# Unread TensorE products in two waits of a Mamba2-and-FFN layer

## What was changed

Three products of `mask` with itself are put ahead of the dt products, into the bank that the gate uses later, and two ahead of the transposes of `x1`, into the bank of the token transposes. Nothing reads what they write.

```diff
+        def unread(dst, n):
+            for _ in range(n):
+                nc.tensor.matmul(dst[:, :], mask[:, 0:P], mask[:, :], start=True, stop=True)
+
+        pe.wait_ge(const_done, 1)
+        unread(ps_gate, 3)
         pe.wait_ge(wdt_lo_done, 1)
         for k in range(KD):
             pe.wait_ge(x_lo_done, k + 1)
...
         for j in range(PAIRS - QP // 2, PAIRS):
             project_out(j)
 
+        pe.wait_ge(x_tok_done, PAIRS)
+        pe.wait_ge(skip_done, PAIRS)
+        unread(ps_tok, 2)
         pe.wait_ge(x1_done, 1)
```

## What the kernel has to compute

```python
# x: (2, 512, 512); heads H = 128, head width 64, state N = 128, groups G = 8, CHUNK = 128
proj = einsum('bsd,ed->bse', x, in_proj_w)            # gate | hBC | dt
hBC = silu(causal_conv4(hBC) + conv_b)                 # -> hs, B, C
dt = clip(softplus(dt + dt_bias), 0, 100)
Y = chunked_scan(hs, B, C, dt, A) + hs * D             # Y_diag + Y_off, per head
g = group_rms_norm(Y * silu(gate)) * norm_w
x = layernorm(x + g @ out_proj_w.T)                    # the first LayerNorm
W = base + mean(|w - base|) * sign(w - base)           # for w1, w2, w3
x = layernorm(x + (silu(x @ W1.T) * (x @ W3.T)) @ W2.T)
```

## Baseline

| what | value |
|---|---|
| time, median of 3 runs | 511.43 us (510.44 to 513.13) |
| the profiled execution's own time | 515.84 us |
| its span, slowest core (core 4) | 514.1 us; the cores from 500.3 to 514.1 us |
| PE busy | 475.7 us, 93% |
| DVE, ACT, POOL busy | 69%, 62%, 59% |
| mean granted clock, core 4 | 0.988 |
| `mask` complete (end of its last GpSimd operation) | 2.74 us |
| first x product (k = 0) starts | 7.07 us |
| last four output products (128x512 f32) | from 462.15 us, 1.96 us together |

### One profiled run, no edit

The page is one execution under the profiler, slowest core; times in us unless marked ns, Lnnn a source line. Parts: engine busy times, 40 slices in busy tenths (PEclk is TensorE's granted clock), DMA queues, the critical chain, the costliest instruction groups (busy, mean ns, idle before and its releaser), DMA issues.

```text
span 514.1 us, 6924 instructions; the slowest of 8 cores (500.3 to 514.1 us)
## 1 busy us (share of the span) xinstructions
PE 475.7 (93%) x2433; PEld 370.4 (72%) x2433; DVE 352.9 (69%) x539; ACT 319.4 (62%) x551; POOL 304.3 (59%) x178
## 2 busy tenths in 40 slices
PE   1889779999999999999999899979999999987995
PEld 1678668888778888788888688768887887753542
DVE  2588479786676678676765776477676856868841
ACT  3766587968696696769656865686788743220110
POOL 1474578598749768774959294919795854201000
PEclk9999899999999999999999999989999999998999
DMA  7526585447927975795599649964984441649000
GB/s 185 185 83 177 162 314 160 150 136 220 318 95 209 299 260 170 214 267 185 164 271 304 229 142 275 313 237 141 287 301 173 159 142 59 192 129 341 26 0 20
DMA packets 35890, 98.87 MB, mean 192 GB/s; under 512 B 3728, under 2 KB 10256, under 8 KB 34832
## 3 DMA queue, kind: packets, MB, share of 16 engines
q1 hardware_dynamic: 35856, 98.43, 61.6%
HBM read 98.08 MB, written 0.33 MB: 191 GB/s over the span
## 4 chain that ended last, share of the span: by engine, by line
PE 43%; issue 15%; DMA 14%; DVE 11%; POOL 8%; ACT 8%; SPq 0%; POOLq 0%; ACTq 0%; DVEq 0%
PE bank L61 9%; PE bank L63 9%; PE bank L62 8%; DMA attn<-cum_rows 8%; PE bank L970 6%; PE bank L943 4%; POOL w_lo L777 4%; DVE attn L544 4%; DVE conv L519 3%; DMA f_raw<-in_w_ffn 3%; PE bank L909 3%; PE bank L947 3%; DMA attn<-in_xT 2%; POOL f_raw L782 2%; POOL g L794 1%
## 5 line engine op out<-in xcount | busy, mean ns | idle before, releaser
L777 POOL TENSOR_TENSOR w_lo<-w_raw,w_hi 128x1024 fp32r<-128x1024 f32 x72 | 178.9, 2486 | 91.4 <-ACT w_hi L362 91.3
L519 DVE SCALAR_TENSOR_TENSOR conv<-bank,par,conv 128x511 f32<-128x511 f32 (+2 forms) x192 | 143.2, 746 | 18.0 <-ACT conv L367 13.4
L61 PE MATMUL bank<-x_hi,w_hi 128*128 128x512 f32 (+1 forms) x324 | 131.7, 407 | 22.0 <-DVE x_lo L633 10.7
L63 PE MATMUL bank<-x_hi,w_lo 128*128 128x512 f32 (+1 forms) x324 | 125.9, 389 | 0.0
L62 PE MATMUL bank<-x_lo,w_hi 128*128 128x512 f32 (+1 forms) x324 | 125.7, 388 | 0.0
L61 PEld LDWEIGHTS bank<-x_hi,w_hi 128*128 128x128 f32 x324 | 62.4, 193 | 35.8 <-issue 13.1
L782 POOL TENSOR_TENSOR f_raw<-f_raw 128x448 f32<-128x448 f32 x48 | 67.8, 1413 | 23.6 <-DMA f_raw<-in_w_ffn 23.5
L362 ACT ACTIVATE w_hi<-w_raw 128x1024 fp32r<-128x1024 f32 x72 | 75.6, 1050 | 7.9 <-DMA w_raw<-in_w_tiles 7.9
L367 ACT ACTIVATE conv<-bank,par 128x512 f32<-128x512 f32 x64 | 49.3, 771 | 45.0 <-PE bank L63 44.9
L943 PEld LDWEIGHTS bank<-x_tok,attn 128*128 128x128 f32 x384 | 52.5, 191 | 33.6 <-issue 25.2
L559 DVE TENSOR_TENSOR x_tok<-bank,w_tab 128x512 f32<-128x512 f32 x64 | 43.9, 686 | 44.9 <-PE bank L909 44.8
(11 more groups left out here) (126 smaller groups left out, 631.0 us busy)
## 6 DMA issues: line engine op xcount, KB each, us to landing
w_raw<-in_w_tiles SPq DMA_DIRECT2D x72, 512.0 KB, 5.2
f_raw<-in_w_ffn SPq DMA_DIRECT2D x48, 448.0 KB, 5.1
wo_raw<-in_w_out SPq DMA_DIRECT2D x58, 256.0 KB, 5.7
attn<-cum_rows SPq DMA_DIRECT2D x8, 1024.0 KB, 8.4
w_early<-in_w_ffn SPq DMA_DIRECT2D x4, 896.0 KB, 9.8
attn<-in_w_ffn SPq DMA_DIRECT2D x4, 896.0 KB, 14.1
w_middle<-in_w_ffn SPq DMA_DIRECT2D x2, 896.0 KB, 5.8
x_tok<-in_w_ffn SPq DMA_DIRECT2D x2, 896.0 KB, 8.2
```

Source lines behind the costliest of these rows:

```text
L61: nc.tensor.matmul(dst, st_hi, mv_hi, start=first, stop=False)
L63: return nc.tensor.matmul(dst, st_lo, mv_hi, start=False, stop=last)
L519: return nc.vector.scalar_tensor_tensor(out=acc, in0=src[:, lo - d:lo - d + n], scalar=scale, in1=acc, op0=ALU.mult, op1=ALU.add)
L777: nc.gpsimd.tensor_tensor(w_lo[m % SPLIT][:, :], w_raw[m % RAW], w_hi[m % SPLIT][:, :].bitcast(F32), ALU.subtract).then_inc(w_lo_done, 1)
```

## Timing with the edit

New time over old: 0.9944, so faster.

| what | before | after |
|---|---|---|
| median of 7 runs | 511.75 us | 508.82 us |
| ratio, 95% interval | | 0.9944 [0.9916, 0.9972] |
| profiled execution: own time, span of the slowest core | 515.84, 514.1 us | 509.27, 507.6 us |
| dt products at 2.4 GHz, of 8 cores | 0 | 7 (the eighth: 2 products of 9) |
| FFN stage (x1 transposes to last down product) without a low clock, of 8 cores | 2 | 7 |

The account below looks back on a forecast made before the run. The prediction took TensorE, 93% busy, to bound the kernel. From 511.4 us it subtracted 0 for the start and 0.5 us for the LayerNorm, rounded for some chance at the start to 510.8 us, range 508.7 to 512.6.

Parts of the forecast that it names:

- The case that was given 0.77: Whole kernel: the time changes by no more than 0.5%; faster by more was given 0.15, slower 0.08.
- That the unread products delay nothing: Start: three products end near 5.4 us, before the first x product at 7.07 us; LayerNorm: two finish before x1 comes.
- The size of an unread product: Both places: a 128x512 f32 product takes about 0.43 us at full clock; three at half clock about 2.6 us.
- That the raised clock would not last until the dt products: Start: the clock falls in the 3.67 us gap ahead of 12.36 us, nine dt products stay at 1.2 GHz, gain 0.
- What the start could bring at most: Start: with dt products at 2.4 GHz, only the later dt chain on ScalarE and VectorE gains, at most 1.9 us.
- What the clock costs behind the LayerNorm: First twelve FFN products: low clock costs 1.6 us, all recoverable; one chance in three of holding, so 0.5 us expected.
- The way to end slower, a low clock in a new place: Extra activity shifts the clock's fall, one more 1.6 us low-clock stretch hits the slowest core, nothing is won: 513.0 us.

## Looking back

### Why the prediction was near in time though steps of it were wrong

The main cause of the gain is TensorE's clock, at both places. With the same products made 8 columns wide, so that TensorE stayed idle, the kernel was not faster (ratio 1.0026 [1.0001, 1.0051]); with full-width products at the LayerNorm alone it was 1.3 us faster (0.9974 [0.9953, 0.9995]), and with those at the start alone 1.5 us (0.9970 [0.9949, 0.9991]). Together they gave 2.9 us (0.9944 [0.9916, 0.9972]). The forecast was 510.8 us with 508.7 to 512.6; 508.82 us is inside by 0.12 us, which is luck as much as judgement, since the forecast had the clock stay low at the start and, in two cases of three, fall at the LayerNorm. The case that was given 0.77, a change within 0.5%, was missed by a little.

**That the unread products delay nothing: right.** At the LayerNorm the transposes of x1 started 2.72 us after the last output product both with and without them. At the start they ended at 7.5 to 8.3 us, while x was only just ready; where they overran it, it was the first quarter's products that moved, and the later quarters, which end the dt products, came after 10 us there.

**The size of an unread product: wrong by two.** The forecast took four rows of the profile, 1.96 us together, for four products. They are two: each f32 product is two rows, 0.43 us apart at full clock, so that a 128x512 product takes 0.86 us. The code says so too (two output products stand there, not four). The three at the start took 4.6 to 5.5 us, not 2.6; the two at the LayerNorm 1.88 us, not 0.86, and left a pause of 1.00 us, not 1.86. So twice the work that the forecast counted on was done in each wait. That this is why the clock held is likely but not shown: no run had products of half that size. The Trainium skill, page "FP8 and Floating Point Precision", section "TensorE Precision Notes", says that a true f32 product makes four passes through the array. At 2.4 GHz four passes of 512 columns are 0.85 us by estimate, and the trace agrees with its 0.86 us.

**That the raised clock would not last until the dt products: wrong, and the step that cost the forecast most (it put the start at nothing, where 1.5 us were measured).** It was argued from one pause of 2.9 us elsewhere, behind which the clock fell. After the change it outlasted pauses of 2.98 us on one core and 3.53 us on another; with both parts 7 cores of 8 ran all nine late dt products at 2.4 GHz (on one of them eight steps in 2.02 us instead of 3.58). One fall of the clock shows that it can fall after such a pause, not that it must. The page "TensorE: Matmul & The Clock Gate" of the Trainium skill, section "What's actually happening", says that a gate sets the clock by how busy TensorE has lately been. The trace agrees: 8-column products in the same places, 1.45 us at the start and 0.51 us at the LayerNorm, held nothing up (dt products 0.43 us apart on the slowest core, and a fall at the LayerNorm on 6 of 8 cores).

**What the start could bring at most: right.** The forecast said that only the dt chain on ScalarE and VectorE would gain, at most 1.9 us. Measured were 1.5 us, with an interval from 0.5 to 2.6 us. The bound itself was a little high: eight steps in 3.58 us take 2.02 us at the raised clock, 1.56 us less. VectorE's first convolution, which stands behind the dt chain in its queue, began at 21.1 to 21.7 us (mean of the cores) in the three kernels with full-width products at the start and at 22.3 to 22.7 us in the three without. Part of that difference is x, which landed earlier in some of these executions. Counted from the fourth dt product, the first convolution came 10.5 to 10.9 us later with full-width products at the start and 11.4 to 11.6 us without. The forecast's gain did not reckon with a clock that then falls in the wait for w_lo, so that the first projection runs at 1.2 GHz, slower than before. That looks like a gain given back, and on one core of the changed kernel VectorE did wait 0.99 us for that projection. In the kernel's time it could not be measured: with two more products in that wait the projection ran at 2.4 GHz and the ratio was the same, 0.9970, with an interval of 1 us to either side. That a gain at the first convolution reaches the end whole is seen on 16 of 48 traced cores, where the x1 transposes start 430.9 to 431.9 us after it in every kernel; on the cores that are held up elsewhere it stays open.

**What the clock costs behind the LayerNorm: right.** Forecast 1.6 us, measured 1.70 us (sixteen products in 13.99 us with a fall and 12.29 us without), and it came through whole to the end of the FFN: from the start of the x1 transposes to the last down product it was 41.87 us with the fall and 40.17 us without. The chance was too low: one in three was given for the clock to hold, and it held on 14 cores of 16 with the full-width products, against 6 of 32 without. The forecast had also read the stage on one core alone; 2 of the 8 cores had no fall before the change, and 2 had one that cost 2.7 to 2.9 us, so the mean gain is 41.7 - 40.4 = 1.3 us.

**The way to end slower, a low clock in a new place: it was there** (the first projection), and the kernel was faster all the same; what it cost is below what the runs can tell.

### What to carry to other kernels

Before counting on the time of a product, compare the rows of a line with the products in the code: an f32 product shows as two rows. Where TensorE waits and its clock falls behind the wait, wide products that nothing reads can keep it up, if they end before the awaited data comes; what that is worth is read from whether the products behind the wait bound anything: 1.3 us of the 1.70 us per fall behind the LayerNorm, and nothing that could be measured at the first projection. Read a clock effect on all cores, since whether it falls after the same pause differs between them.

### What the runs showed of the hardware that was not expected

- The length of a pause does not settle the clock. It was held through 3.53 us on core 0 of the changed kernel, and had fallen after 2.35 us (products 0.43 us apart) on core 3 of the same execution.
- The granted clock in the profile reads 1.00 before the first change of the clock, even where the products are 0.43 us apart, which is the pace at 1.2 GHz. In the first stage only the distance between products tells the clock.
- A fall behind the LayerNorm cost 1.4 to 1.7 us on some cores and 2.6 to 3.0 us on others; in 14 of the 16 longer cases the transposes of x1 were already slow (1.11 us for the four instead of 0.66), in the other two they took 0.87 and 0.66 us.
